# Attention and feed-forward over eight images: where six score units and the last two output products are issued

### What is the reference?

```python
# layer 0: attention over the 4096 positions of an image (C = 192, heads' width 24)
beta = softmax(q @ k.T)
x = x + gamma * ((beta @ v) @ w_o)
# layer 1: layer norm, a scan direction chosen from the image's gradients, feed-forward along the scan
xn = layernorm(x) * norm_w + norm_b
d  = argmax(relu(scores(grad(xn)) @ sel_w1.T + sel_b1) @ sel_w2.T + sel_b2)
h  = scan(xn, d) @ fc1_w.T + fc1_b              # 192 -> 384
h  = gelu(depthwise_conv3(h) + conv_b)
out = x + h @ fc2_w.T + fc2_b                   # 384 -> 192
```

### What does the change do?

- The loop over seven images is written out on every engine.
- In the middle stage only score units 0 to 2 are issued, beside the last three projections. Units 3, 4 and 5 of the first six, and the last transposition of v, stand between the first products of chunks 0 and 1 and after those of chunk 1. The first products take banks 3, 4, 5 in rising order and wait for the maxima of units 0 and 1 and for the projections' copies, not for the maximum of all six units.
- The last round of the feed-forward's loop is written out. The second products of chunks 6 and 7 go to banks 4, 5 and 2, 3, and the last chunk has a third slot of `T`, so that its middle tap no longer waits for the second products of chunk 5. Score units 22 and 23 and the row of maxima stand between halves of the last three second products. VectorE takes the taps of the last two chunks ahead of the last three maxima.
- Attention's first scores wait for the addition of chunk 6 before reusing banks 4 and 5.

```diff
-        T = sb("T", [P, 2, M1, CH])
+        T = sb("T", [P, 3, M1, CH])
...
-            return 3 if isinstance(j, int) and j == 0 else 7
+            return 7
 
         def hidden_bank(m):
 
-            return 3 + (M1 - 1 - m)
+            return 3 + m
 
         def ahead_bank(quarter, k):
 
-            return 2 if isinstance(quarter, int) and quarter == 0 else 0
+            return (2, 2, 0, 0, 6, 0)[k] if isinstance(quarter, int) and quarter == 0 else 0
+
+        def output_bank(c, h):
+
+            if isinstance(c, int) and c >= NCH - 2:
+                return (4, 2)[c - (NCH - 2)] + h
+            return 6 + h
...
             prepare(0)
             first_window(0)
-            with sp.Fori(0, B - 1) as b:
+            for b in range(B - 1):
                 attention(b)
...
-            def middle_tap(b, c, s):
-
-                act.wait_ge(fc2_done, b * (2 * NCH) + c * 2 + 2)
+            def middle_tap(b, c, u, s):
+
+                if s < 2:
+                    act.wait_ge(fc2_done, b * (2 * NCH) + c * 2 + 2)
                 act.wait_ge(h_ready, b * (NCH * M1) + c * M1 + 2 * M1)
                 for m in range(M1):
-                    ins = nc.scalar.activation(T[:, s, m, :], HB[:, s, m, 1:CH + 1], ACT.Identity,
+                    ins = nc.scalar.activation(T[:, s, m, :], HB[:, u, m, 1:CH + 1], ACT.Identity,
                                                bias=CB[:, m:m + 1], scale=CW[:, m, 1:2])
                 ins.then_inc(mid_ready, 1)
...
-                middle_tap(b, NCH - 1, 1)
+                middle_tap(b, NCH - 1, 1, 2)
                 gelu(b, NCH - 2, 0)
-                gelu(b, NCH - 1, 1)
+                gelu(b, NCH - 1, 2)
...
-                ahead(n, 0, (U_LATE,))
                 if n is not None:
                     low_parts(n, NCH - 1)
-                    copy_v(n, NCH - 1)
-                ahead(n, 0, range(U_LATE + 1, FIRST))
...
+                if n is not None:
+                    copy_v(n, NCH - 1)
+                ahead(n, 0, (3,))
                 first_tap(b, 0, 0)
+                ahead(n, 0, (4, 5))
                 halos(b, 1, 1)
                 last_tap(b, 0, 0)
                 first_tap(b, 1, 1)
-                with dve.Fori(0, NCH // 2 - 1) as i:
-                    for u in range(2):
-                        ahead(n, i + 1, (3 * u, 3 * u + 1))
-                        halos(b, i * 2 + (u + 2), u)
-                        last_tap(b, i * 2 + (u + 1), 1 - u)
-                        ahead(n, i + 1, (3 * u + 2,))
-                        add_layer1(b, i * 2 + u)
-                        first_tap(b, i * 2 + (u + 2), u)
-                end_ahead(n)
+
+                def chunk(i, u):
+                    ahead(n, i + 1, (3 * u, 3 * u + 1))
+                    halos(b, i * 2 + (u + 2), u)
+                    last_tap(b, i * 2 + (u + 1), 1 - u)
+                    ahead(n, i + 1, (3 * u + 2,))
+                    add_layer1(b, i * 2 + u)
+                    first_tap(b, i * 2 + (u + 2), u)
+
+                with dve.Fori(0, NCH // 2 - 2) as i:
+                    chunk(i, 0)
+                    chunk(i, 1)
+                chunk(NCH // 2 - 2, 0)
+
+                halos(b, NCH - 1, 1)
+                last_tap(b, NCH - 2, 0)
+                first_tap(b, NCH - 1, 1, 2)
+                ahead(n, QT - 1, (3,))
                 nc.vector.memset(HB[:, 1, :, CH + 1:CH + 2], 0.0).then_inc(halo, 1)
                 dve.wait_ge(halo, b * (NCH + 1) + NCH + 1)
-                last_tap(b, NCH - 1, 1)
+                last_tap(b, NCH - 1, 1, 2)
+                ahead(n, QT - 1, (4,), 2)
+                ahead(n, QT - 1, (5,))
+                add_layer1(b, NCH - 3)
+                end_ahead(n)
                 add_layer1(b, NCH - 2)
+                dve.wait_ge(out_ready, b * NCH + NCH)
+                dve.sem_inc(late_added, 1)
                 add_layer1(b, NCH - 1)
...
+                        if isinstance(j, int) and j == 0 and u == 1:
+
+                            pe.wait_ge(out_ready, b * NCH + 1)
+                            carry(pe)
                         scores_for_max(b, j * (4 * QT) + (AHEAD + u), slot, u % QT, 2 * (u % 2), 1)
 
                 for q in range(NQ):
@@ -910,6 +940,10 @@
                         t = WARM * q + g
                         if units or t < 2:
 
+                            if isinstance(j, int) and j == 0 and t == 0:
+
+                                pe.wait_ge(late_added, b + 1)
+                                carry(pe)
                             pe.wait_ge(exp_done, b * (NCH * NT) + j * NT + (t + 1))
...
+            def take_direction(b):
+                pe.wait_ge(dir_ready, b * 2 + 2)
+                carry(pe)
+                return pe.value_load(DI[0:1, 0:1], min_val=0, max_val=15)
...
+                        if c == NCH - 1:
+
+                            pe.wait_ge(xtc_ready, n * NCH + (NCH + 2))
+                            carry(pe)
                         scores_ahead(n, 0, (c - U_FROM,))
-                if n is not None:
-                    scores_ahead(n, 0, (U_LATE,))
-                    v_by_key(n, NCH - 1)
-                direction = None
-                if b is not None:
-                    pe.wait_ge(dir_ready, b * 2 + 2)
-                    carry(pe)
-                    direction = pe.value_load(DI[0:1, 0:1], min_val=0, max_val=15)
-                if n is not None:
-                    scores_ahead(n, 0, range(U_LATE + 1, FIRST))
+                if n is None:
+                    direction = take_direction(b)
                 return direction
 
             def feed_forward(b, n, direction):
...
-                            if n is not None and isinstance(c, int) and c == 0 and hidden_bank(m) == 3:
-
-                                pe.wait_ge(max_done, n * PAIRS + (FIRST + 2))
+                            if n is not None and isinstance(c, int) and c == 0:
+
+                                if m == 0:
+                                    pe.wait_ge(max_done, n * PAIRS + (2 + 2))
+                                else:
+                                    pe.wait_ge(low_done, n * NCH + (NCH - 2 + m + 2))
...
-                    pe.wait_ge(out_ready, b * NCH + c + 1)
+                    if output_bank(c, 0) == 6:
+
+                        pe.wait_ge(out_ready, b * NCH + c + 1)
+                    else:
+
+                        pe.wait_ge(h_ready, b * (NCH * M1) + (NCH * M1 + M1))
+                        if output_bank(c, 0) == 2 and n is not None:
+
+                            pe.wait_ge(max_done, n * PAIRS + (AHEAD - 1 + 2))
...
                         if h < len(between):
-                            ahead(*between[h])
+                            if between[h] != "row":
+                                ahead(*between[h])
+                            elif n is not None:
+
+                                pe.wait_ge(out_ready, b * NCH + (NCH - 1))
+                                maximum_row(n, 0)
 
                 hidden(0)
+                ahead(0, (3,))
+                if n is not None:
+                    v_by_key(n, NCH - 1)
                 hidden(1)
+                if n is not None:
+
+                    pe.wait_ge(v_ready, n * NCH + (NCH + 1))
+                    carry(pe)
+                ahead(0, (4, 5), None, 1)
                 if n is not None:
                     for copied in parts_copied[1:]:
                         pe.wait_ge(copied, n * 64 + 64)
                         carry(pe)
-                with pe.Fori(0, NCH // 2 - 1) as i:
+                def early(i):
                     hidden(i * 2 + 2)
                     ahead(i + 1, (0,))
                     project_out(i * 2, 0, ((i + 1, (1,)), (i + 1, (2,))))
                     hidden(i * 2 + 3)
                     ahead(i + 1, (3,))
+
+                with pe.Fori(0, NCH // 2 - 2) as i:
+                    early(i)
                     project_out(i * 2 + 1, 1, ((i + 1, (4,)), (i + 1, (5,))))
-                project_out(NCH - 2, 0)
+                early(NCH // 2 - 2)
                 if n is not None:
 
                     pe.wait_ge(h_ready, b * (NCH * M1) + (NCH * M1 + M1))
-                    maximum_row(n, 0)
-                project_out(NCH - 1, 1)
+                    carry(pe)
+                project_out(NCH - 3, 1, ((QT - 1, (4,), 2, 1),))
+                project_out(NCH - 2, 0, ((QT - 1, (5,), 0, 1),))
+                project_out(NCH - 1, 2, ("row",))
```

More of the change, by code:

```diff
@@ L38 @@
 U_FROM = 5
-U_LATE = NCH - U_FROM
 def conv_seq_two_layers(nc, x, wqkv, wo, gamma, nwb, nwc, nbc, nb0, sw1, sb1, sw2, sb2,
@@ L177, in conv_seq_two_layers @@
         out_ready = sem("out_ready")
+        late_added = sem("late_added")
         stored = sem("stored")
@@ L364, in attention @@
                     add_bias(b, c)
-            with pool.Fori(0, B - 1) as b:
+            for b in range(B - 1):
                 attention(b)
@@ L496, in feed_forward @@
                 hidden_chunk(b, 0, 0)
```

(101 more changed lines are left out.)

### What did one profiled run look like?

How to read it: one execution, slowest core, us unless ns; L and a number is a source line. 1 busy time by engine, 2 the same in 40 slices (tenths; PEclk the granted TensorE clock), 3 DMA queues, 4 the chain that set the end, 5 groups by cost and what they waited for, 6 DMA issues and landing times. The chain is left out here.

```text
span 2839.0 us, 47744 instructions
## 1 busy us (share of the span) xinstructions
PE 2663.7 (94%) x12668; PEld 1491.0 (53%) x12668; DVE 1886.9 (66%) x2957; ACT 1949.1 (69%) x3324; POOL 407.4 (14%) x1356
## 2 busy tenths in 40 slices
PE   6999999998999998999989999999998999999978
PEld 3454465544655456554565545655455554555536
DVE  4786477755777467784667836787376874677725
ACT  3578756776567765777657786577865778567765
POOL 0022100221012200112001220012200222002220
PEclk8899999999999999999999999999999999999989
DMA  3000311012100121001210012100211002110001
GB/s 98 23 26 15 86 38 31 26 31 69 49 27 20 30 75 44 27 20 35 69 44 27 26 45 58 46 21 25 65 44 42 26 18 77 32 42 27 22 6 45
DMA packets 140936, 112.06 MB, mean 39 GB/s; under 512 B 9546, under 2 KB 135466, under 8 KB 140810
## 3 DMA queue, kind: packets, MB, share of 16 engines
q1 hardware_dynamic: 140810, 110.35, 13.7%
HBM read 51.60 MB, written 25.17 MB: 27 GB/s over the span
## 5 line engine op out<-in xcount | busy, mean ns | idle before, releaser
L563 DVE TENSOR_REDUCE MP<-PS 128x1 f32<-128x1024 f32 (+1 forms) x1024 | 1222.3, 1220 | 407.4 <-PE PS L838 406.7
L454 ACT ACTIVATE PE_<-PS 128x512 f32<-128x512 f32 x2048 | 1107.7, 596 | 387.6 <-PE PS L920 380.2
L920 PE MATMUL PS<-QA,KA 128*128 (+1 forms) x2048 | 735.0, 439 | 23.8 <-ACT PE_ L454 17.1
L838 PE MATMUL PS<-KA,QC 128*128 128x512 f32 (+1 forms) x2048 | 671.9, 432 | 48.4 <-DVE MP L563 45.3
L920 PEld LDWEIGHTS PS<-QA,KA 128*128 128x128 f32 x2048 | 349.9, 190 | 568.9 <-ACT PE_ L454 487.4
L892 PE MATMUL PS<-PE_,V 128*32 128x512 f32 x4096 | 550.2, 609 | 0.2
L838 PEld LDWEIGHTS PS<-KA,QC 128*128 128x128 f32 x2048 | 380.5, 195 | 158.3 <-DVE MP L563 74.5
L1027 PE MATMUL PS<-XNT,W 96*128 (+1 forms) x768 | 354.1, 616 | 4.5 <-issue 4.5
L1056 PE MATMUL PS<-W,T 128*128 128x192 f32 x1536 | 284.0, 339 | 45.8 <-DVE X L729 26.9
L329 POOL TENSOR_TENSOR TMP<-ST 128x4 f32<-128x4 f32 x192 | 36.2, 205 | 1978.9 <-DVE ST L597 1978.9
L1056 PEld LDWEIGHTS PS<-W,T 128*128 128x128 f32 x1536 | 265.4, 198 | 69.5 <-ACT T L493 61.5
(11 more groups left out here) (88 smaller groups left out, 1665.0 us busy)
## 6 DMA issues: line engine op xcount, KB each, us to landing
XL<-in_x SPq DMA_DIRECT2D x64, 384.0 KB, 3.5
XR<-in_x SPq DMA_DIRECT2D x64, 384.0 KB, 3.3
out_x<-X SPq DMA_DIRECT2D x64, 384.0 KB, 2.6
QC<-QA SPq DMA_DIRECT2D x208, 64.0 KB, 1.9
QA<-QA SPq DMA_DIRECT2D x64, 128.0 KB, 2.4
KA<-KA SPq DMA_DIRECT2D x64, 128.0 KB, 2.4
QC<-QA SPq DMA_DIRECT2D x8, 384.0 KB, 3.4
W<-in_fc SPq DMA_DIRECT2D x2, 288.0 KB
```

The costliest lines, as they stand in the source:

```text
L454: nc.scalar.activation(PE_[:, t % PS_SLOTS, :], PS[:, score_bank(j, t), :], ACT.Exp).then_inc(exp_done, 1)
L563: nc.vector.tensor_reduce(where, PS[:, bank:bank + 2, :], AX.XY, ALU.max).then_inc(max_done, 1)
L838: ins = nc.tensor.matmul(PS[:, bank + h, :], QC[:, slot * P:(slot + 1) * P], keys, start=True, stop=True)
L920: nc.tensor.matmul(PS[:, score_bank(j, t), :], KA[:, t * P:(t + 1) * P], QA[:, bass.ds(j * CH, CH)], start=True, stop=True).then_inc(s2_do ...
```

### What were the times without the change?

| | |
|---|---|
| median of three runs | 2841.41 us |
| the profiled execution: its time, its span | 2840.85 us, 2839.0 us |
| TensorE busy (matmul) | 2663.7 us, 94% |
| VectorE busy | 1886.9 us, 66% |
| ScalarE busy | 1949.1 us, 69% |
| GpSimd busy | 407.4 us, 14% |
| granted TensorE clock, whole span | 0.966 of full |
| granted clock, end of one middle stage and first products (679 to 704 us) | 0.86, TensorE busy 20.31 of 25.00 us |
| granted clock, inside the feed-forward (704 to 730 us) | 1.00, TensorE busy 25.81 of 26.00 us |
| granted clock, end of the feed-forward and next attention (762 to 778 us) | 0.89, TensorE busy 11.27 of 16.00 us |

### What happened to the run time?

New time over old: 0.9546, so faster.

With the change the kernel takes 2712.0 us (median of four runs, 2703.57 to 2723.49) against 2841.02 us before: the ratio is 0.9546, with a 95% interval of 0.9508 to 0.9583.

A forecast was written before the change was run, and what follows sets the result against it. TensorE was taken to set the time; 5.9 us (middle stage) plus 4.7 us (feed-forward's end) give 10.6 us at seven boundaries, 74 us, plus about 4 us for the last image: 2841.4 - 78 = 2763, taken as 2765 us, range 2742 to 2797.

The forecast's parts named there:

- TensorE sets the time at the seam: Inside the feed-forward TensorE is busy almost without a gap, so a gap before or behind it is paid in full per image.
- Middle stage, three waits for maxima and the low clock behind them: End of middle stage: most of 4.58 + 1.3 + 0.5 = 6.4 us goes; 5.9 us gained after keeping 0.5 us.
- a new wait of the first gelu: After the middle stage: the first gelu would newly wait behind VectorE's extra maxima, 0.5 us kept back.
- End of the feed-forward without the loop: Feed-forward's end: of 6.4 us lost, 4.7 us counted as gained including the loop's turn; last image about 4 us.
- the first wait (3.43 us): Feed-forward's end: TensorE's wait for additions freeing banks 6 and 7, removed by new banks, third slot and earlier taps.
- the chain from the last tap through gelu to the last second products: Feed-forward's end: this dependency was expected to remain after the change; no size of its own was given.
- Loses 1.00 us where the loop turns: Turn of the image loop: TensorE loses 1.00 us, which the written-out loop removes.
- The risk named, stalls for the instructions of written-out images: Written-out images: each engine stalls, some 12 us at each of seven boundaries; about 2850 us; chance of slower 0.04.

### Why was the prediction wrong in size?

The kernel took 129 us less where 76 us were forecast. The main cause of the 129 us is that TensorE no longer stands still at the seam between two images, and so no longer runs at a low clock behind it. By the two profiles, 75.6 of 118.4 us are idle time that went and 42.8 us are shorter busy time for the same matmuls, of which about 32 us are the clock (an estimate from the time at work at the lower clock, 153.7 us before and 89.2 us after, where work takes twice as long). By runs of the parts, the score units moved out of the middle stage, alone, give 63.2 us, the written-out end of the feed-forward, alone, 29.5 us, and writing out the image loop gives 32.2 us on top of both (43.1 us alone): 124.9 of 129.0 us. The rest of 4 us is not attributed.

- **TensorE sets the time at the seam: right.** After the change TensorE makes up 84% of the chain that ended last (the work and waits followed back from the last instruction). It is busy for 18.60 of 19.17 us ahead of the first second product and for all of the 13.23 us ahead of the next attention, and the inside of the feed-forward did not become shorter (53.81 us before, 54.43 after).
- **Middle stage, three waits for maxima and the low clock behind them, 5.9 us per image or 41 us: right in mechanism, mis-sized.** With only the score units moved beside the first products the kernel took 63.2 us less, and the stretch from the third score unit to the first second product took 19.17 us instead of 27.49 us, 8.32 us per image. The waits of 4.58 us went as forecast. The low clock had been put at 1.3 + 0.5 us, but the busy time fell by 2.80 us (21.40 to 18.60 us). With useless matmuls in the waits, at full clock and in the old order, the three chunks took 15.71 us instead of 17.36 and the unit ahead of them 0.73 instead of 1.22, so 2.14 of the 2.80 us are shown to be the clock and 0.66 us are not attributed. And 0.5 us had been kept back for a new wait of the first gelu; instead the wait there fell from 1.51 to 0.57 us. Seven times 8.32 us are 58.2 us; where the other 5 us of the 63.2 lie was not traced.
- **End of the feed-forward without the loop, 3.7 us per image and 4 us for the last, 30 us: right in number, in part by luck.** Alone it gave 29.5 us, but two errors offset each other. The forecast took almost all of its 3.7 us from the first wait (3.43 us), which left next to nothing for the low clock at chunk 6, and held that the chain from the last tap through gelu to the last second products would remain. After the whole change no wait is left there, and the 24 second products that had taken 5.82 us take 4.28 us or less: the stretch from the sixth second product to the next attention fell from 20.13 to 13.23 us, that is 5.9 us without the 1.00 us of the loop's turn. With the loop kept, the stall at the turn grew from 1.00 to 2.43 us, and the stretch took 16.18 us.
- **"Loses 1.00 us where the loop turns", 7 us for the loop: the step that failed.** The loop alone, written out, gave 43.1 us, on TensorE alone 35.5 us. The 1.00 us was only the first of two stalls: 1.91 us more stood three microseconds later under the name of a maximum of VectorE, and behind the first TensorE ran at a granted clock of 0.63, so that attention took 9.20 us to its first weighted sums, and 6.04 us without the loop. The loop also jumps back six times and not seven: with the loop alone written out the second to seventh images became shorter by about 6.5 us each, and the first and the eighth did not.
- **The risk named, stalls for the instructions of written-out images: did not come.** From the second image on TensorE shows no idle time before attention's first scores, and the larger of the two instruction queues carried 73 packets instead of 83.

The Trainium skill, page "TensorE: Matmul & The Clock Gate", section "What's actually happening", describes two rates of TensorE, 1.2 GHz when it idles and 2.4 GHz when it is busy, of which the lower is the default. The traces agree: with matmuls of no use in the waits the second products of chunk 6 went from 5.82 to 4.14 us, and the kernel took 20 us less.

### What carries over to other kernels?

In this kernel a wait of TensorE cost its row and then what the clock took behind it. To size both, compare stretches that begin and end at the same instructions, and not single rows, whose ends overlap. Look behind a loop's turn for a second stall and a low clock, and try the loop written out on that one engine before pricing it at its first row. What a row names as the end of a wait is inferred: when the idle time stays where it is although the wait has moved, it belongs to something else.

### What did the runs show of the hardware that was not expected?

- TensorE's loop turn came with two stalls, 0.87 to 1.28 and 1.63 to 2.45 us over the six turns of the kernel before, and 2.40 to 2.48 and 1.81 to 2.30 us in the change with its loop kept; both vanish when TensorE's loop is written out. That its instructions arrive late behind the jump is argued: the profile shows nothing that TensorE waited for, and in one kernel 2.53 us of idle time lie between the two halves of one score unit. No run shows the arrival itself. The Trainium skill, page "Advanced Engine Details and Errata", section "Control Flow Timing", gives about 51 ns for a branch and 108 ns for a compare and branch. The shortest of these stalls, 0.87 us, is eight times the larger figure, so the branch itself is not what they consist of.
- Written-out images needed no more traffic for instructions: 65 packets and 1.06 MB in the larger of the two instruction queues with only the loop written out, 83 and 1.36 MB before.
- The low clock at attention's start is not settled by the loop alone. In the first 12.2 us of attention of the second to seventh images the granted clock was 1.00 with only the loop written out, 0.72 before, and 0.86 after the change, which has no loop turn either. In the last 15.5 us of the same attentions it was 1.00 with only the loop written out and 0.89 after the change. The third image's attention took 212.23 us with only the loop written out and 215.24 us after the change. The four runs of the change differ by 20 us, with mean clocks of 0.981 (2723.49 us) to 0.989 (2703.57 us). What makes the clock fall there in one kernel and not in the other was not tried and stays open.
